# State-space layers: half of softplus from relu, log and sigmoid, and the side work of three engines placed at other units

## The edit

Softplus is now computed as half its value, and the threshold is 2^-7 instead of 2^-8: the bias of dt is halved, Abs and Relu scale by 0.5, A is multiplied by -2 instead of -1, and the copy of `du` scales by 2. The small part is w = relu(|v| + log(threshold)) followed by sigmoid(log(threshold / 2) - w), both over 128x2048 on ScalarE; they replace two Square and two Identity over 128x1024. VectorE's clip (line 2349, 128x2048, once a turn) is gone, as are GpSimd's two multiplies a turn by `z` (line 2090). In the first turn VectorE has two multiplies less. Many of the side operations stand at other units.

```diff
@@ the names of the steps @@
-        acd, acy, pog = signal("scalar_d", "sh0 sq0 sh1 sq1 du0a du0b du1a du1b"), ...
+        acd, acy, pog = signal("scalar_d", "small du0a du0b du1a du1b"), ...
@@ GpSimd @@
-                def small_part(j, half):
-                    b = blocks(half)
-                    po.wait_ge(*acd.at(f"sq{half}", j))
-                    tt(poly[:, b, :], poly[:, b, :], z[:, b, :], ALU.mult).then_inc(*pof(f"pl{half}"))
-
                 def rate_sum(j, half, steps):
                     b = blocks(half)
-                    po.wait_ge(*pof.at(f"pl{half}", j))
+                    po.wait_ge(*acd.at("small", j))
                     po.wait_ge(*steps.at(f"ll{half}", j))
...
                         if k == 2:
                             rate_sum(it, 1, pol)
-                        if it > 1 and k in (3, 4):
-                            centre(it - 2, k - 3)
-                        if k == 5:
+                        if k == 4:
                             rate_input(it, 1, pol)
-                        if it > 1 and k == 6:
+                        if it > 1 and k in (5, 6):
+                            centre(it - 2, k - 5)
+                        if it > 1 and k == 7:
                             weight(it - 2)
-                        if it > 1 and k == 7:
+                        if it > 1 and k == 8:
                             offset(it - 2)
                         if k == 9:
                             gate(it, 0)
-                        if it + 1 < TURNS and k == 11:
+                        if it + 1 < TURNS and k == 12:
                             large_part(it + 1, 0, pof)
-                        if it + 1 < TURNS and k == 12:
-                            small_part(it + 1, 0)
                         if it + 1 < TURNS and k == 13:
                             rate_sum(it + 1, 0, pof)
                         if it + 1 < TURNS and k == 14:
                             rate_input(it + 1, 0, pof)
-                        if it + 1 < TURNS and k == 15:
-                            small_part(it + 1, 1)
@@ ScalarE @@
                 def copy_u(j, c):
-                    if c == 0:
-                        a.wait_ge(*pof.at("pl1", j - 1))
                     a.wait_ge(*ppf.at(f"u{c}", j))
...
-                        av(z[:, c, :], bank[1 - c % 2][:, :], ACT.Abs, bias=colj(j, c, DTB))
-                        av(delta[:, j % 2, c, :], bank[1 - c % 2][:, :], ACT.Relu, bias=colj(j, c, DTB)).then_inc(*acf(f"d{c}"))
+                        av(z[:, c, :], bank[1 - c % 2][:, :], ACT.Abs, scale=0.5, bias=colj(j, c, DTB))
+                        av(delta[:, j % 2, c, :], bank[1 - c % 2][:, :], ACT.Relu, scale=0.5, bias=colj(j, c, DTB)).then_inc(*acf(f"d{c}"))
 
                 def softplus2(j):
                     a.wait_ge(*acf.at("d3", j))
-                    av(z, z, ACT.Exp, scale=-1.0).then_inc(*acf("ze"))
+                    a.wait_ge(*acd.at("du1b", j - 1))
+                    av(full(poly), z, ACT.Relu, scale=2.0, bias=shift[:, 0:1]).then_inc(*acf("w"))
+                    a.wait_ge(*acf.at("w", j))
+                    av(z, z, ACT.Exp, scale=-2.0).then_inc(*acf("ze"))
 
                 def softplus_log(j):
                     a.wait_ge(*acf.at("ze", j))
                     a.wait_ge(*pol.at("dl1", j - 1))
                     av(full(lnv), z, ACT.Ln, bias=1.0).then_inc(*acf("ln"))
+
+                def softplus_main(j):
                     a.wait_ge(*acf.at("ln", j))
-                    av(full(lnv), full(lnv), ACT.Relu, bias=shift[:, 0:1]).then_inc(*acf("mx"))
-
-                def softplus3(j, half):
-                    a.wait_ge(*dvf.at("zs", j))
-                    a.wait_ge(*acd.at("du1b", j - 1))
-                    square = poly[:, blocks(half), :]
-                    av(square, z[:, blocks(half), :], ACT.Square, scale=3.0 ** -0.5, bias=shift[:, 1:2]).then_inc(*acd(f"sh{half}"))
-                    a.wait_ge(*acd.at(f"sh{half}", j))
-                    av(square, square, ACT.Identity, bias=shift[:, 3:4]).then_inc(*acd(f"sq{half}"))
+                    av(full(lnv), full(lnv), ACT.Relu, scale=0.5, bias=shift[:, 1:2]).then_inc(*acf("mx"))
+
+                def softplus_small(j):
+                    a.wait_ge(*acf.at("w", j))
+                    av(full(poly), full(poly), ACT.Sigmoid, scale=-1.0, bias=shift[:, 3:4]).then_inc(*acd("small"))
 
                 def inputs(it, half):
                     kb, tb = before(half * HALF, it, 1)
                     a.wait_ge(*(pol if half else pof).at(f"du{half}", it))
                     for c, part in enumerate("ab"):
                         a.wait_ge(*dvs.at(f"bx1_{kb}{part}", tb))
-                        av(du[c][:, :], poly[:, half * CU + c, :], ACT.Copy).then_inc(*acd(f"du{half}{part}"))
+                        av(du[c][:, :], poly[:, half * CU + c, :], ACT.Copy, scale=2.0).then_inc(*acd(f"du{half}{part}"))
...
                             softplus1(j, (2, 3))
                         if k == 9:
                             copy_y(it, 0)
-                        if more and k == 9:
+                        if more and k == 10:
                             softplus2(j)
-                        if more and k == 10:
+                        if more and k == 11:
                             softplus_log(j)
-                        if more and k in (11, 12):
-                            silu_z(j, 2 * k - 22)
-                            silu_z(j, 2 * k - 21)
+                        if more and k == 12:
+                            softplus_main(j)
                         if more and k in (12, 13):
-                            softplus3(j, k - 12)
-                        if it > 1 and k == 1:
-                            root(it - 2)
+                            silu_z(j, 2 * k - 24)
+                            silu_z(j, 2 * k - 23)
+                        if more and k == 14:
+                            softplus_small(j)
                         if it and k == 1:
                             copy_y(it - 1, 1)
-                        if it and k == 14:
+                        if it > 1 and k == 0:
+                            moments(it - 2)
+                        if it > 1 and k == 2:
+                            root(it - 2)
+                        if it and k == 15:
                             residual(it - 1)
-                        if it and k == 15:
-                            moments(it - 1)
+                moments(TURNS - 2)
@@ VectorE @@
-                nc.vector.memset(shift[:, 0:1], -float(np.log1p(SMALL)))
-                nc.vector.memset(shift[:, 1:2], -(3.0 ** 0.5) / 4.0)
+                nc.vector.memset(shift[:, 0:1], math.log(SMALL))
+                nc.vector.memset(shift[:, 1:2], -SMALL / (2.0 + SMALL))
                 nc.vector.memset(shift[:, 2:3], LN_EPS)
-                nc.vector.memset(shift[:, 3:4], 13.0 / 16.0)
-                tsc(full(A), full(A), -1.0, None, ALU.mult).then_inc(prepared, 1)
+                nc.vector.memset(shift[:, 3:4], math.log(SMALL / 2.0))
+                tsc(colv[:, :, DTB], colv[:, :, DTB], 0.5, None, ALU.mult)
+                tsc(full(A), full(A), -2.0, None, ALU.mult).then_inc(prepared, 1)
                 v.wait_ge(prepared, 3)
-
-                def clip(j):
-                    v.wait_ge(*acf.at("ln", j))
-                    tsc(z, z, SMALL, None, ALU.min).then_inc(*dvf("zs"))
...
-                        if more and k == 10:
-                            clip(j)
-                        if it > 1 and k == 2:
+                        if it > 1 and k == 3:
                             inverse(it - 2)
@@ TensorE @@
-                        if it and k == 11:
+                        if it and k == 12:
                             out(it - 1, acf.at("z3", j if more else it))
```

More of the change, by code:

```diff
@@ L5 @@
 import numpy as np
+import math
 import concourse.bass as bass
@@ L1892, in moe @@
         moe_experts(nc, g, m)
-SMALL = 2.0 ** -8
+SMALL = 2.0 ** -7
 NL6, DI, DSTATE, DCONV, DTR = 4, 512, 16, 4, 16
@@ L1953, in mamba @@
         pps = signal("tensor_s", "D0 " + " ".join(f"y{k}" for k in us[:HALF]) + " D1 " + " ".join(f"y{k}" for k in us[HALF:]))
-        acf = signal("scalar_f", f"xT {each('u')} {each('v')} pr {each('d')} ze ln mx {each('z')}")
+        acf = signal("scalar_f", f"xT {each('u')} {each('v')} pr {each('d')} w ze ln mx {each('z')}")
         acs, act_ = signal("scalar_s", per("dA")), signal("scalar_t", "res lnmean lnvar lnsqrt")
-        dvf, dvs = signal("vector_f", "zs"), signal("vector_s", per("bx0", "bx1", "sc0", "sc1"))
-        acd, acy, pog = signal("scalar_d", "sh0 sq0 sh1 sq1 du0a du0b du1a du1b"), signal("scalar_y", "y0 y1"), signal("gate", "gate0 gate1")
+        dvs = signal("vector_s", per("bx0", "bx1", "sc0", "sc1"))
+        acd, acy, pog = signal("scalar_d", "small du0a du0b du1a du1b"), signal("scalar_y", "y0 y1"), signal("gate", "gate0 gate1")
         dvt = signal("vector_t", "lnrstd")
```

(30 more changed lines are left out.)

## The computation

```python
u, z = jnp.split(x @ in_w, 2, axis=-1)
u = jax.nn.silu(cb + sum((up[:, k:k + L, :] * cw[:, k] for k in range(D_CONV))))
proj = u @ xpw                      # dt | Bm | Cm
delta = jax.nn.softplus(dt @ dtw + dtb)
A = -jnp.exp(A_log)
def step(h, inp):                   # scanned over the 512 positions
    d_t, b_t, c_t, u_t = inp
    dA = jnp.exp(d_t[..., None] * A)
    h = dA * h + (d_t * u_t)[..., None] * b_t[:, None, :]
    return (h, jnp.einsum('bdn,bn->bd', h, c_t))
y = (y + u * Dp) * jax.nn.silu(z)
out = y @ ow                        # then residual and layer norm
```

## Where the time went without the edit

| What | Value |
|---|---|
| time, median of 3 runs | 3489.33 us (3488.97 to 3490.24) |
| the profiled execution | 3498.05 us, span 3494.5 us |
| VectorE, TensorE, GpSimd, ScalarE busy over the span | 78%, 82%, 60%, 56% |
| scans, VectorE, 128x512 (line 2425) | 1024, 1193.9 us busy, 1212 ns each |
| input products, VectorE, 128x512 (line 2421) | 1024, 658.6 us busy, 696 ns each |
| products by C, GpSimd, 128x1024 (line 2133) | 512, 1217.9 us busy, 2401 ns each |
| the polynomial's multiply, GpSimd (line 2090), 1420 to 3140 us | 28, 61.3 us busy, 2190 ns each |
| table loads of ScalarE before `dA` (line 2288) | 91, 116.8 us busy, 1283 ns each |

### One profiled run, no edit

One profiled execution on the slowest core, in us unless ns is written; L12 is line 12 of the kernel. 1 busy time (PEld: TensorE's weight loads), 2 busy tenths in 40 slices (PEclk: granted clock), 3 DMA queues, 4 the chain that ended last, 5 costly groups with the idle time before them and its releaser, 6 DMA issues. The chain is left out here.

```text
span 3494.5 us, 49675 instructions
## 1 busy us (share of the span) xinstructions
PE 2850.3 (82%) x18386; PEld 1568.1 (45%) x18386; DVE 2727.2 (78%) x4601; ACT 1948.8 (56%) x3313; POOL 2091.6 (60%) x1175
## 2 busy tenths in 40 slices
PE   7968888576599378999999999999999999658633
PEld 3458777443477223344443444444443444234412
DVE  4667766655211339999999999999999999967598
ACT  3434443543111057778877788778877788425244
POOL 0026565221300318899999999999999999922100
PEclk9968788687699679999999999999999999979856
DMA  1000000101233334444444454444544444420000
GB/s 57 0 2 4 4 4 4 28 1 34 105 129 129 55 114 149 162 151 176 154 151 164 147 178 153 154 154 157 174 156 149 160 151 155 152 71 1 23 6 19
DMA packets 121628, 344.02 MB, mean 98 GB/s; under 512 B 15739, under 2 KB 46610, under 8 KB 120626
## 3 DMA queue, kind: packets, MB, share of 16 engines
q1 hardware_dynamic: 115506, 332.31, 28.1%
q0 software_dynamic: 3072, 6.00, 1.0%
q10 hardware_dynamic: 2816, 2.62, 0.2%
HBM read 328.61 MB, written 14.68 MB: 98 GB/s over the span
## 5 line engine op out<-in xcount | busy, mean ns | idle before, releaser
L2133 POOL TENSOR_TENSOR mb_h<-mb_h,mb_BC 128x1024 f32<-128x1024 f32 x512 | 1217.9, 2401 | 165.5 <-DVE mb_h L2425 165.4
L2425 DVE TENSOR_TENSOR_SCAN mb_h<-mb_dA,mb_bx 128x512 f32<-128x512 f32 x1024 | 1193.9, 1212 | 18.6 <-ACT mb_dA L2288 18.6
L2521 PE MATMUL mb_y<-mb_h,ident 128*128 128x512 f32 x2048 | 950.2, 605 | 116.7 <-POOL mb_h L2133 116.5
L2288 ACT ACTIVATE mb_dA<-mb_delta,mb_A 128x511 f32<-128x511 f32 x1024 | 659.4, 712 | 180.7 <-DVE mb_h L2425 177.4
L2521 PEld LDWEIGHTS mb_y<-mb_h,ident 128*128 128x128 f32 x2048 | 373.8, 190 | 655.9 <-issue 393.7
L2421 DVE TENSOR_TENSOR mb_bx<-mb_du,mb_BC 128x512 f32<-128x512 f32 x1024 | 658.6, 696 | 1.9 <-ACT mb_du L2232 1.9
L250 PE MATMUL mb_p<-mb_xT,mb_in_w 128*128 128x512 f32 x512 | 239.4, 612 | 19.0 <-ACT mb_sz L2192 13.5
L250 PE MATMUL mb_p<-mb_upad,mb_convd 128*128 128x512 f32 x512 | 225.0, 592 | 0.8 <-ACT mb_upad L2180 0.8
L1837 DVE TENSOR_TENSOR me_h<-me_s,me_p 128x320 f32<-128x320 f32 x64 | 31.2, 488 | 221.8 <-ACT me_s L1814 221.8
L1791 POOL DMA_INDIRECT me_y<-expert_results,slot x32 | 31.1, 972 | 259.4 <-DMA expert_results<-me_oe 250.0
L763 POOL COPY rs_vs<-rw_v 128x256 f32<-128x256 f32 x16 | 8.4, 525 | 277.2 <-PEq L81 210.6
(11 more groups left out here) (452 smaller groups left out, 5480.5 us busy)
## 6 DMA issues: line engine op xcount, KB each, us to landing
mb_BC<-mamba_BC SPq DMA_DIRECT2D x256, 1024.0 KB, 5.2
me_W<-in_L_ffn_W SPq DMA_DIRECT2D x24, 1024.0 KB, 9.6
mb_in_w<-in_L_attn_in_proj_w SPq DMA_DIRECT2D x4, 1024.0 KB, 4.9
mb_convd<-in_mamba_taps SPq DMA_DIRECT2D x4, 1024.0 KB, 7.4
expert_rows<-me_zero SPq DMA_DIRECT2D x1, 2560.0 KB, 10.6
x<-in_x SPq DMA_DIRECT2D x4, 512.0 KB, 4.8
me_xe<-expert_rows SPq DMA_DIRECT2D x8, 256.0 KB, 10.7
expert_results<-me_oe ACTq DMA_DIRECT2D x8, 256.0 KB, 7.6
```

The lines of the kernel that those rows point to most:

```text
L2133: tt(hk, hk, buffer(k, it)[:, 1, :, :], ALU.mult).then_inc(*pos(f"hc_{k}{part}"))
L2288: i = av(dA[k % 2][:, c, s, 1:], delta[:, it % 2, mc, 1:], ACT.Exp, scale=A[:, MC * layer(it) + mc, n:n + 1])
L2425: nc.vector.tensor_tensor_scan(h[k % NBUF][:, c, s, :], dA[k % 2][:, c, s, :], bx[s][:, :], 0.0, ALU.mult, ALU.add).then_inc(*dvs(f"sc{s}_ ...
L2521: i = mm(ybank[c][:, :], m.ident[:, :], h[k % NBUF][:, c, s, :], start=False, stop=e == HALF - 1 and s == SU - 1)
```

## On the chip

The kernel now needs 2.0% more time.

| | before | changed |
|---|---|---|
| time, median of 6 runs each | 3489.15 us (3486.78 to 3492.44) | 3558.41 us (3553.71 to 3562.63) |
| ratio to before, 95% interval | | 1.0197 (1.0184 to 1.021) |
| span of the profiled execution | 3494.5 us | 3558.2 us |

The changed kernel is slower by 3558.41 - 3489.15 = 69.3 us, where 19 us less were forecast. The two lines of busy time by stretch that follow are of the changed kernel (columns as in the earlier trace rows: us busy and instructions of TensorE, its weight loads, VectorE, ScalarE, GpSimd; then granted clock, DMA share, GB/s).

A forecast was written before the change was run, and what follows sets the result against it. The prediction took VectorE to bound the state-space stretch. Savings of 21.9 (clip) and 12.3 us (decay wait), less 15 us of stalls and 1 us for the first turn, gave 3489.3 - 18 = about 3471 us; it predicted 3470, range 3460 to 3484.

The forecast's parts named there:

- 19 us less were forecast: Whole kernel: predicted 3470 us, range 3460 to 3484, with chance 0.85 for faster by over 0.2%.
- VectorE sets the end in this stretch: State-space stretch: VectorE, busy 99.17 of 100 us, sets the end; taking out its clip saves 21.9 us over 15 turns.
- The 0.82 us wait for the decays in unit 13 may shrink: VectorE's unit 13: ScalarE's exponential moves behind dA of unit 10, so this wait may shrink, at most 12.3 us.
- The moments and the later output product delay the copy of y: ScalarE's copy of y comes 2 to 3 us later against 1.9 us slack, stalling about 1 us a turn, 15 us.
- TensorE waits at unit 10 for a silu that now comes at unit 12: TensorE's unit 10: with the late start VectorE stalls 3 us a turn instead of 1, losing 30 us more.
- the way to the other side: Strongest slower case: TensorE's unit 10 silu wait gives about 3501 us; chance 0.06 for slower by over 0.2%.
- The rest of the sum: Whole kernel: clip and decay savings less stalls and first-turn cost, 21.9 + 12.3 - 15 - 1 = 18 us gained.
- the 1 us put down to the first turn: First turn: the longer chain on ScalarE costs about 1 us more.

## Afterwards

### Why the kernel became slower, and why the prediction missed it

The main cause of the measured 69.3 us is the place of one operation in the sequence of ScalarE: the silus of the gate moved from units 11 and 12 to units 12 and 13, with a relu ahead of the first, while TensorE still makes the second pair of gate products in unit 10 and needs the banks that the first two silus read. TensorE waits 5.1 us a turn, its clock falls (to 0.54 over the next products in the turn looked at), and these take 6.2 us on average instead of 3.6 us. With the silus alone put back the kernel took 3477.6 us, against 3558.4 us for the changed kernel and 3492.1 us for the kernel before, timed beside it. (The changed kernel was timed earlier; counted from each one's own kernel before, the two are 69.3 + 14.5 = 83.8 us apart.) So the rest of the change is a gain of 14.5 us, and the late silus cost about 81 us. About 40 us of these go with the falling clock: with TensorE's wait filled by products with zeros, and the silus as late as before, the kernel took 3518.1 us.

The kernel before shows how close this was. Below, ScalarE's first two silus there and TensorE's second gate products: the first silu, which frees the bank, ended at 1592.4 us, and the products started at 1592.44 us. In 14 turns TensorE's weight load for them waited for that silu, 9.4 us in all. There was no room for a later silu.

```profile
1591.79 1.09 ACT L2192 ACTIVATE mb_sz<-mb_p 128x512 f32<-128x512 f32 x2
```

```profile
1592.44 3.70 PE L250 MATMUL mb_p<-mb_xT,mb_in_w 128*128 128x512 f32 x8
```

Point by point:

- *VectorE sets the end in this stretch, and removing the clip saves 15 x 1.46 = 21.9 us.* Right for the kernel before and for the kernel with the silus put back, where VectorE is again busy 100.00 of the 100 us from 1600. In the changed kernel VectorE no longer sets the end, so the saving is there (its busy time fell by 22.1 us, from 2727.2 to 2705.1 us) and is spent waiting.
- *The 0.82 us wait for the decays in unit 13 may shrink, up to 12.3 us.* Wrong. With the silus put back, VectorE's waits for decays were 17.7 us against 18.6 us before. Why they stayed was not tried.
- *The moments and the later output product delay the copy of y by 2 to 3 us. Between the sum of unit 3 and VectorE's unit 7 there are 1.9 us of slack, so about 1 us a turn is lost, 15 us in all.* Wrong in place and size. The row was read one unit off: in the kernel before, the sum that ended at 1557.7 us is the fifth since TensorE's start of the turn at 1517.62 us, so that of unit 4. The sum of unit 3 and the start of VectorE's unit 7 are these, 1559.54 - 1547.40 = 12.1 us apart:

```profile
1543.81 3.59 PE L2521 MATMUL mb_y<-mb_h,ident 128*128 128x512 f32 x8
```

```profile
1559.54 1.30 DVE L2421 TENSOR_TENSOR mb_bx<-mb_du,mb_BC 128x512 f32<-128x512 f32 x2
```

  With the silus put back and the moments and the output product where the change put them, TensorE's wait for the copy of y was 1.2 to 2.0 us a turn against 1.2 us before. VectorE lost 3.0 us in all instead of 15 us, in four turns, and not to a sum but to ScalarE's copy of `du` for unit 8. In the changed kernel that wait was 1.6 us in ten turns, 16.1 us in all, with TensorE late for the other reason: with the moments alone put back the kernel still took 3553.9 us.
- *TensorE waits at unit 10 for a silu that now comes at unit 12.* This is the step that failed. The forecast named it, but only as the way to the other side, gave it 2 us of VectorE's time a turn (30 us), and left it out of the sum; it measured about 81 us. It had to be in the sum: the silu's new time follows from the order of ScalarE's instructions, and the old one left no room (1592.4 against 1592.44 us). Even with the wait put in, two terms would have been missing: the slow products behind an idle stretch (2.6 us a turn), and that the delay is paid at several places. VectorE waited 30.3 us for the copy of `du` behind the late output product, 16.1 us for the one behind the late projection, 10 us more than before for decays, and 24.9 us for B and C behind the weights that a queue holds back until the last gate product.
- *The rest of the sum: 21.9 + 12.3 - 15 - 1 = 18 us gained.* With the silus put back, the stretch from the first scan to the last was 1790.3 - 1772.7 = 17.6 us shorter. That this is so near is luck in part: of 12.3 us for decays 0.9 us came, and of 15 us of stalls 3.0 us. The first scan starts at 1283.21 us in the kernel before and in the changed one, so the 1 us put down to the first turn does not show.

That each engine goes through its list in order is what makes one late operation reach so far: the sum of unit 11, whose input from GpSimd was there from 2065.8 us on, stood behind the blocked products until 2074.26 us. The Trainium skill, "TensorE: Matmul & The Clock Gate", section "Architectural detail: the array is 16× 32×32, not 1× 128×128", states a strict first-in, first-out order for ScalarE and VectorE and that TensorE can pull weight loads ahead of products in flight; the trace agrees in that these sums, which are products, were not pulled ahead.

Two things stay open. The same move of the silus cost 19.7 us when it was made alone in the kernel before, and about 81 us in the changed kernel. There the wait is longer (5.1 against 3.0 us a turn) and the relu and the later output product are in the sequence too, but no run parts these. And how the 40 us that are left with the gate products at the full clock divide over the waits for `du`, for decays and for the weights was not tried one by one.

### What to carry to other kernels

When an operation is moved in one engine's sequence, list for both sides who waits for whom and check the pairs that cross: here a silu of ScalarE at unit 11 that frees a bank for TensorE at unit 10 was just in time, and at unit 12 it was a wait of 3.0 to 5.1 us a turn, though ScalarE had a quarter of its time to spare. Where TensorE is nearly always busy (94.65 of 100 us here), price such a wait as its length plus the slow products after it, and follow the delay through every queue behind it, the DMA queue too. Check each wait against the kernel's own conditions too, as the releaser that a profile names is inferred: where two operations end close together, it can name the wrong one (2035.71 and 2035.79 us here). If the wait can't be taken away, products with zeros into an open sum can keep the clock up; here they gave back 40 us of 81.

### What the runs showed of the hardware that was not expected

- Products of 5.3 us a turn that add only zeros made the kernel faster by 1.1%, since the granted clock stayed at 1.00 instead of 0.54 in the stretch behind them. Reading one column 512 times over as the moving operand cost the same as real data: twelve instructions in 5.32 us (0.44 us each), against eight in 3.60 us (0.45 us each) with states.
- How much idleness costs the clock is not the same each time. In the kernel with the filled wait, two starts of a turn's sum each stood behind a wait of 3.35 us; the one at 1738.25 us took 3.58 us (granted clock 0.54), the one at 1852.39 us 1.98 us (1.00). With the silus put back, a wait of 2.02 us was followed by 3.66 us (0.53), one of 1.17 us by 1.98 us (1.00).
- In the changed kernel a switch of ScalarE's table cost 1.28 us and nothing more: the silu at 2067.01 us starts where the load from 2065.72 us ends, and the load starts where the relu before it ends.
